# A macaron block on eight cores: one score pass with transposed probabilities, and layer norm in two column halves

## The diff under test

Layer norm: `emit_stats` and `emit_apply` become one `emit_statsapply`, which loads, squares and sums the blocks in two halves of 1024 tokens, and applies chunks 0 and 1 piece by piece between the squares of the second half, chunks 2 and 3 afterwards. The row broadcasts get two sets of buffers in place of one.

Heads: there is one score pass, query-major, over four PSUM banks. ScalarE takes the exponential of each chunk with the chunk's own maximum and its row sum; VectorE combines the chunks' factors and denominators in small operations of up to four columns and scales each chunk; TensorE transposes the probabilities in squares of 128 x 128 by products with the identity, into two banks, ScalarE copies them out, and the context product reads them with the columns above the diagonal left off. The key-major pass, its triangle mask `triT`, the ones-row and ones-matrix products, and the reciprocals of 128 x 512 are gone. Query projection and rotation stand at the start of each head, in one PSUM bank, and ScalarE copies the queries where VectorE did. The context block is copied, not multiplied.

```diff
+        def apply_piece(c, d):
+            if st["pend"]:
+                ve.wait_ge(ns.sYa.sem, ya0 + st["nya"])
+                st["pend"] = False
+            if c not in started:
+                ve.wait_ge(ns.sBce.sem, bce0 + 2 * (c + 1))
+                started.add(c)
+            off = d * 2048 + c * 512
+            ns.ve_edge(ve, ve.tensor_tensor(Dn[:, D_SPARE:D_SPARE + 512],
+                                            A[:, off:off + 512],
+                                            mb_m(c), op=AluOpType.subtract))
+            i = ve.tensor_tensor(A[:, off:off + 512], Dn[:, D_SPARE:D_SPARE + 512],
+                                 mb_r(c), op=AluOpType.mult)
+            if d == DBLK - 1:
+                ns.sYa.inc(i)
+                st["nya"] += 1
+                st["pend"] = True
+            else:
+                ns.ve_edge(ve, i)
+
+        for ix, (cp, d) in enumerate(TL):
+            ns.pA.wait(ve, pa0 + ix)
+            if ix >= 2:
+                ve.wait_ge(ns.sSqf.sem, sqf0 + ix - 1)
+            slot = D_SQ + (ix % 2) * 1024
+            ns.sSq.inc(ve.tensor_tensor(Dn[:, slot:slot + 1024],
+                                        A[:, d * 2048 + cp * 1024:d * 2048 + (cp + 1) * 1024],
+                                        A[:, d * 2048 + cp * 1024:d * 2048 + (cp + 1) * 1024],
+                                        op=AluOpType.mult))
+            if cp == 1:
+                apply_piece(0, d)
+                apply_piece(1, d)
+            if d == DBLK - 1:
+                fin_smalls(2 * cp)
+                fin_smalls(2 * cp + 1)
+        for d in range(DBLK):
+            apply_piece(2, d)
+            apply_piece(3, d)
...
-                te.matmul(sl[:, 0:512], A[:, kf(h) + tau * 128:kf(h) + (tau + 1) * 128],
-                          A[:, qf(h) + J * 512:qf(h) + (J + 1) * 512],
-                          start=True, stop=False)
...
-                ns.sMM.inc(te.matmul(sl[:, 0:512], ns.onesr_bf[:], nrow(gj),
-                                     start=False, stop=True))
...
-                i2 = te.matmul(MB[gj % 2][:, 0:512], ns.onesm_bf[:], pts(GT),
-                               start=(tau == 0), stop=(tau == 4 * J + 3))
...
+            def emit_tp(i):
+                te.wait_ge(ns.sVe.sem, hb_ve + ve_nrm(i, len(_chunks(i)) - 1))
+                g_lo = _cg(i - 1) if i > 0 else 0
+                ng = (i + 4) // 4
+                for gi in range(ng):
+                    gg = g_lo + gi
+                    pb = ns.pbA if gg % 2 == 0 else ns.pbB
+                    if gg >= 2:
+                        te.wait_ge(ns.sEv.sem, hb_ev + ev_g(gg - 2))
+                    elif h > 0:
+                        te.wait_ge(ns.sEv.sem, B(h - 1, ev0, D_EV) + ev_g(_cg(NT - 1) - 2 + gg))
+                    m = min(4, i + 1 - 4 * gi)
+                    for mi in range(m):
+                        tau = 4 * gi + mi
+                        mmi = te.matmul(pb[:, mi * 128:(mi + 1) * 128],
+                                        A[:, pr(h, i) + tau * 128:pr(h, i) + (tau + 1) * 128],
+                                        ns.ident_bf[:], start=True, stop=True)
+                    ns.sMM2.inc(mmi)
+
+            def emit_pv(J):
+                te.wait_ge(ns.sEv.sem, hb_ev + ev_g(_cg(4 * J + 3) - 1))
+                te.wait_ge(ns.sEv.sem, hb_ev + 12)
+                if h > 0 or J > 0:
+                    te.wait_ge(ns.sRES.sem, hb_res + J)
+                for tau in range(4 * J + 4):
+                    c0 = max(0, tau - 4 * J) * 128
+                    i = te.matmul(CTX[:, c0:512] if CTX is not ns.pbD else ns.pbD[:, c0:512],
+                                  A[:, vv(h) + tau * 128:vv(h) + (tau + 1) * 128],
+                                  A[:, A_PT + tau * 512 + c0:A_PT + (tau + 1) * 512],
+                                  start=(tau == 0), stop=(tau == 4 * J + 3))
+                ns.sMM.inc(i)
+
+            for i in range(NT):
+                chs = _chunks(i)
+                for k, (kc, N) in enumerate(chs):
+                    seq = _CS[i] + k
+                    gseq = h * D_G + seq
+                    diag = (k == len(chs) - 1)
+                    if gseq >= 4:
+                        te.wait_ge(ns.sG.sem, g0 + gseq - 3)
+                    mmi = te.matmul(SLOT[gseq % 4][:, 0:N],
+                                    A[:, qf(h) + i * 128:qf(h) + (i + 1) * 128],
+                                    A[:, kf(h) + kc:kf(h) + kc + N],
+                                    start=True, stop=not diag)
+                    if diag:
+                        off = i * 128 - kc
+                        mmi = te.matmul(SLOT[gseq % 4][:, off:off + 128], ns.ident_bf[:],
+                                        ns.tri_sb[:], start=False, stop=True)
+                    ns.sMM.inc(mmi)
+                j = i - 2
+                if j >= 0:
+                    emit_tp(j)
+                    if j % 4 == 3:
+                        emit_pv(j // 4)
+            emit_tp(NT - 2)
+            emit_tp(NT - 1)
+            emit_pv(3)
...
+            def emit_alpha(i):
+                par = i % 2
+                nc = len(_chunks(i))
+                se.wait_ge(ns.sVs.sem, hb_vs + vs_idx[("ms", i)])
+                ns.sSc.inc(se.activation(ns.lgf[:, L_AL + par * 4:L_AL + par * 4 + nc],
+                                         ns.lgf[:, L_NM + par * 4:L_NM + par * 4 + nc],
+                                         AF.Exp, bias=ns.lgf[:, L_NMS + par:L_NMS + par + 1],
+                                         scale=-1.0))
+
+            def emit_evacs(i):
+                J = i // 4
+                cb = i - 4 * J
+                g_lo = _cg(i - 1) if i > 0 else 0
+                ng = (i + 4) // 4
+                if J > 0:
+                    se.wait_ge(ns.sMM.sem, hb_mm + mm_idx[("pv", J - 1)])
+                elif h > 0:
+                    se.wait_ge(ns.sMM.sem, B(h - 1, mm0, D_MM) + mm_idx[("pv", 3)])
+                for gi in range(ng):
+                    gg = g_lo + gi
+                    pb = ns.pbA if gg % 2 == 0 else ns.pbB
+                    se.wait_ge(ns.sMM2.sem, hb_mm2 + 4 + gg + 1)
+                    m = min(4, i + 1 - 4 * gi)
+                    base = A_PT + 4 * gi * 512 + cb * 128
+                    if m > 1:
+                        dst = A[:, base:base + m * 512].rearrange("p (t x) -> p t x", x=512)[:, :, 0:128]
+                        srcp = pb[:, 0:m * 128].rearrange("p (t x) -> p t x", x=128)
+                    else:
+                        dst = A[:, base:base + 128]
+                        srcp = pb[:, 0:128]
+                    ns.sEv.inc(se.copy(dst, srcp))
+
+            for i in range(NT):
+                par = i % 2
+                for k, (kc, N) in enumerate(_chunks(i)):
+                    seq = _CS[i] + k
+                    se.wait_ge(ns.sVs.sem, hb_vs + vs_idx[("mx", i, k)])
+                    gt = 16 * h + i
+                    if gt >= 4:
+                        pi, ph = (gt - 4) % 16, (gt - 4) // 16
+                        se.wait_ge(ns.sMM2.sem, B(ph, mm20, D_MM2) + mm2_tp_last(pi))
+                    if gt >= 2:
+                        pi, ph = (gt - 2) % 16, (gt - 2) // 16
+                        se.wait_ge(ns.sVe.sem, B(ph, ve0, D_VE) + ve_nrm(pi, 0))
+                    ns.sG.inc(se.activation(A[:, pr(h, i) + kc:pr(h, i) + kc + N],
+                                            SLOT[(h * D_G + seq) % 4][:, 0:N], AF.Exp,
+                                            bias=ns.lgf[:, L_NM + par * 4 + k:L_NM + par * 4 + k + 1],
+                                            scale=1.0,
+                                            accum_out=ns.lgf[:, L_DEN + par * 4 + k:L_DEN + par * 4 + k + 1]))
+                emit_alpha(i)
+                if i - 2 >= 0:
+                    emit_evacs(i - 2)
+            emit_evacs(NT - 2)
+            emit_evacs(NT - 1)
...
+            def emit_fin(i):
+                par = i % 2
+                nc = len(_chunks(i))
+                ve.wait_ge(ns.sG.sem, hb_g + g_exp(i, nc - 1))
+                ve.wait_ge(ns.sSc.sem, hb_sc + i + 1)
+                ns.ve_edge(ve, ve.tensor_tensor(ns.lgf[:, L_TS + par * 4:L_TS + par * 4 + nc],
+                                                ns.lgf[:, L_AL + par * 4:L_AL + par * 4 + nc],
+                                                ns.lgf[:, L_DEN + par * 4:L_DEN + par * 4 + nc],
+                                                op=AluOpType.mult))
+                ns.ve_edge(ve, ve.reduce_sum(ns.lgf[:, L_DS + par:L_DS + par + 1],
+                                             ns.lgf[:, L_TS + par * 4:L_TS + par * 4 + nc], axis=AX))
+                ns.ve_edge(ve, ve.reciprocal(ns.lgf[:, L_RD + par:L_RD + par + 1],
+                                             ns.lgf[:, L_DS + par:L_DS + par + 1]))
+                ns.ve_edge(ve, ve.tensor_scalar(ns.lgf[:, L_SC + par * 4:L_SC + par * 4 + nc],
```

(130 more changed lines are left out.)

372 lines of the change are left out of this document (77 added, 295 removed).

## What the kernel has to compute

```python
def layernorm(x):
    m = mean(x, -1); v = var(x, -1)
    return (x - m) / sqrt(v + 1e-5)

q = rmsnorm(x @ wq_a.T) @ wq_b.T          # 32 heads x (64 plain + 64 rotary)
kv = rmsnorm(ckv) @ wkv_b.T               # 32 heads x (64 keys + 128 values)
scores = einsum('bqhd,bkhd->bhqk', q_full, k_full) * softmax_scale
scores = where(causal, scores, finfo.min)
attn = softmax(scores, -1)
out = einsum('bhqk,bkhd->bqhd', attn, v) @ wo.T

x = x + 0.5 * ffn(layernorm(x))
x = x + attention(layernorm(x))
x = x + 0.5 * ffn(layernorm(x))
```

## Where the time went without the edit

| | before |
|---|---|
| time, median of 3 runs | 9735.62 us (9549.33 to 10100.65) |
| time of the profiled execution | 9549.33 us |
| its span, slowest core | 9547.8 us |
| PE busy | 7060.3 us (74%) |
| PEld busy | 2494.2 us (26%) |
| DVE busy | 2463.4 us (26%) |
| ACT busy | 1089.3 us (11%) |
| mean granted TensorE clock, slowest core | 0.755 |

### One profiled run, no edit

One profiled execution on the slowest core, in us unless ns is written; L12 is line 12 of the kernel. 1 busy time (PEld: TensorE's weight loads), 2 busy tenths in 40 slices (PEclk: granted clock), 3 DMA queues, 4 the chain that ended last, 5 costly groups with the idle time before them and its releaser, 6 DMA issues.

```text
span 9547.8 us, 77626 instructions; the slowest of 8 cores (9499.5 to 9547.8 us)
## 1 busy us (share of the span) xinstructions
PE 7060.3 (74%) x25940; PEld 2494.2 (26%) x25940; DVE 2463.4 (26%) x4413; ACT 1089.3 (11%) x1846; POOL 222.3 (2%) x423
## 2 busy tenths in 40 slices
PE   3399993766777777777777777777677787439999
PEld 1144440321221222222212222222133333114444
DVE  3400014113333333333333333333200000341000
ACT  0000000001222122122222222221200000000000
POOL 0000000000000000000000000000000000000000
PEclk7699997876666666666666666666688898869999
DMA  5056653110000000000000000000143333403433
GB/s 80 0 138 145 150 140 62 31 28 13 5 7 7 5 7 6 7 7 5 7 7 5 7 7 5 7 6 7 43 104 83 88 81 83 87 0 94 113 109 108
DMA packets 205068, 453.74 MB, mean 48 GB/s; under 512 B 27601, under 2 KB 49490, under 8 KB 204306
## 3 DMA queue, kind: packets, MB, share of 16 engines
q0 software_dynamic: 59840, 177.65, 10.6%
q1 hardware_dynamic: 135634, 237.57, 8.5%
q10 hardware_dynamic: 9216, 33.56, 1.3%
HBM read 440.44 MB, written 152.31 MB: 62 GB/s over the span
## 4 chain that ended last, share of the span: by engine, by line
PE 67%; DVE 17%; DMA 7%; issue 6%; ACT 2%; DVEq 1%; SPq 0%; POOL 0%; ACTq 0%; POOLq 0%
PE scores L586 9%; DVE lgf L1375 5%; PE scores L1479 5%; PE pbA L1297 4%; PE scores L1278 4%; DVE Cf L1362 4%; PE scores L1270 4%; PE pbD L1285 3%; DMA Ff<-fw_wo 2%; PE pbC L1183 2%; PE pbA L586 2%; PE pbB L1285 2%; PE pbD L586 2%; PE pbB L586 2%; PE pbC L586 2%
## 5 line engine op out<-in xcount | busy, mean ns | idle before, releaser
L1375 DVE TENSOR_REDUCE lgf<-scores 128x1 f32<-128x512 f32 (+3 forms) x1280 | 733.3, 607 | 2124.9 <-PE scores L1236 1559.6
L1236 PE MATMUL scores<-A 128*128 128x512 bf16 (+3 forms) x1280 | 517.9, 444 | 569.9 <-DVE lgf L1375 567.6
L586 PE MATMUL scores<-A,Ff 128*128 128x512 bf16 x4096 | 889.3, 379 | 0.0
L1324 ACT ACTIVATE A<-scores 128x512 bf16<-128x512 f32 x896 | 534.8, 597 | 1207.3 <-PE scores L1278 1207.1
L1297 PE MATMUL pbA<-A 128*128 128x512 bf16 x1280 | 666.1, 520 | 7.9 <-DVE ctxstg L1366 7.4
L1479 PE MATMUL scores<-A,Ff 128*128 128x512 bf16 x2048 | 476.6, 398 | 130.0 <-DMA Ff<-fw_wo 130.0
L1270 PE MATMUL scores<-A 128*128 128x512 bf16 x896 | 512.0, 571 | 31.1 <-ACT Ff L1316 31.1
L586 PEld LDWEIGHTS scores<-A,Ff 128*128 128x128 bf16 x4096 | 400.8, 98 | 483.3
L1278 PE MATMUL scores<-Ff,onesr_bf 1*128 1x512 bf16 x896 | 488.5, 545 | 0.0
L1285 PE MATMUL pbD<-A,onesm_bf 128*128 128x512 bf16 x768 | 387.0, 504 | 0.2 <-ACT A L1324 0.2
L1204 PE MATMUL pbC<-A 128*64 128x512 bf16 x256 | 132.1, 619 | 313.5 <-DVE A L1348 232.8
(11 more groups left out here) (239 smaller groups left out, 7292.5 us busy)
## 6 DMA issues: line engine op xcount, KB each, us to landing
Cf<-x0t SPq DMA_DIRECT2D x128, 256.0 KB, 3.8
Ff<-fw_base POOLq DMA_DIRECT2D x64, 512.0 KB, 7.0
basebf<-Ff POOLq DMA_DIRECT2D x64, 512.0 KB, 4.7
x1t<-Cf SPq DMA_DIRECT2D x128, 256.0 KB, 6.0
Cf<-x1t SPq DMA_DIRECT2D x128, 256.0 KB, 3.2
Ff<-fw_wo POOLq DMA_DIRECT2D x64, 512.0 KB, 8.4
x2t<-Cf SPq DMA_DIRECT2D x128, 256.0 KB, 3.1
Cf<-x2t SPq DMA_DIRECT2D x128, 256.0 KB, 3.2
```

The source lines that it names most:

```text
L586: i = te.matmul(banks[c] if ob % 2 else banks[c][:, 0:512], Ff[:, (si % 2) * 2048 + k * 128:(si % 2) * 2048 + (k + 1) * 128], A[:, dglob * ...
L1236: mmi = te.matmul(sl[:, 0:N], A[:, qf(h) + i * 128:qf(h) + (i + 1) * 128], A[:, kf(h) + kc:kf(h) + kc + N], start=True, stop=not diag)
L1324: ns.sG.inc(se.activation(pts(GT), SBX[TSLOT[("T", h, J, tau)]][:, 0:512], AF.Exp))
L1375: ns.sVs.inc(ve.reduce_max(ns.lgf[:, L_NM + par * 4 + k:L_NM + par * 4 + k + 1], SB4[SLOTMAP[("q", h, i, k)]][:, 0:N], axis=AX, negate=True))
```

## A guess before measuring

TensorE was taken to pace the old head stage, hand-offs the new loop. 9548 less 320 (heads) and about 200 (normalisation stages) gave about 9030 us; predicted 9050, range 8600 to 9600.

## Timing with the edit

The kernel now needs 9.4% less time.

The changed kernel is faster: 8816.28 us, median of 14 runs (8652.71 to 8961.14), against 9739.74 us (9523.34 to 10156.03). The ratio is 0.9056, with a 95% interval of 0.901 to 0.9103. The forecast was 9050 us.

A forecast was written before the change was run, and what follows sets the result against it.

The forecast's parts named there:

- That TensorE paces the head stage: Head stage before the change: TensorE sets the pace, busy 757.64 of 1000 us at a granted clock of 0.64.
- The columns, counted as equal: Head stage: dropping the key-major score pass, ones-row and denominator products cuts TensorE's columns from about 140,000 to 83,000 a head.
- The length of the new head: Changed head: loop with context products 82 us, tail 11, projections and rotation about 42; sum 135 us, 320 us saved in all.
- The reciprocals: Head stage: four reciprocals of 3.36 us a head are gone; no separate saving was given for them.
- The layer norms: Three normalisation stages: half the apply moves under the second half of a load of about 160 us, saving 60 to 70 each.
- The strongest way to the other side: Head loop: the chain from maximum to transpose does not overlap; head 158 us, kernel about 9,780 us, slower; slower given 0.14.

## Afterwards

### Why the prediction was right in direction and too small

The forecast was 9050 us, 5% faster: 320 us from the head stage and 200 us from the layer norms. Measured were 864 us in the head stage and 31 us outside it. The range (8600 to 9600) holds the time because the second error took back a part of the first, and that is luck: 9548 less 864 and the 200 us forecast of the layer norms would have been 8484 us, below the range.

**That TensorE paces the head stage** was right. It was busy 111 of 146.5 us a head; the change leaves 64 of 119.5. The main cause of the gain is this work taken off TensorE in the head stage, 47 us a head, and the dearest part of it in the kernel before were the 40 products a head with the row of ones, which bring the maximum into the scores. Taking those alone out of the kernel before brought a head to 115.3 us, which gains more than the whole change does; giving them 128 rows in place of one, with all work left, brought it to 123.0 us, and TensorE's granted clock from 0.64 to 0.74. In a tile of 128 keys and 512 queries in the kernel before, their weights load only as they start, the starts around them stand 0.53 to 0.57 us apart and not 0.43, and the tile runs at 1.2 GHz; a tile of the kernel with 128 rows ran at 2.4 GHz, its starts 0.215 us apart. The Trainium skill, page "TensorE: Matmul & The Clock Gate", section "What's actually happening", says that the clock is released by how busy the array has been; the trace agrees as far as the two levels are there; which of them was granted changed with nothing but the form of these products, although TensorE counted as busy in both. The page's 426.7 and 215.7 ns between starts of 512 columns (section "Wait — 56ns, not 53.3ns?") are the 0.43 and 0.215 us seen here. The second score pass was never taken out alone, so how the 27 us a head divide among the products that went stays open.

**The columns, counted as equal** (140,000 to 83,000 a head) was a step that the runs did not bear out. With 32 of the 40 denominator products out, a head took 146.8 us as before, at a clock of 0.59; the forecast, which had the clock of 0.64 before it, never asked which products kept it there. The changed kernel's own clock of 0.62 shows that its gain is less work at a low clock, not a higher clock: TensorE is idle there 46% of the time. Put back into the changed kernel, one-row products cost 9.2 to 9.8 us a head, at a clock of 0.57 to 0.59, and 128-row ones 3.6, at 0.69. So 40 products of this form were worth 31.2 us a head where TensorE is busy most of the time, and a third of that in the looser kernel.

**The length of the new head** was the term of the sum that was mis-sized: 135 us forecast (82 loop, 11 tail, 42 projections), 119.5 measured (66, 15, 38). The forecast's own parts of the projections, 12 for the queries, 10 for the rotation and 17 for keys and values, add up to 39 and not to 42, so they were right, and the sum should have been 132. Nearly all of the error is the loop. Of rows with four chunks the forecast had 6.8 us; the last two of a head start 5.9 us apart (4067.7 and 4073.6 us). The forecast put the exponential, the factor, two copies, transposes and the next scores in line behind the minimum. In the trace three of the four exponentials are under way or done when the maxima end, so a part of that line overlaps; VectorE is busy 44 of the loop's 66 us, ScalarE 39, so much of the waiting for hand-offs is still there.

**The reciprocals**, four of 3.36 us a head, were named as gone but not priced. Replaced by copies in the kernel before, they gave about 7 us a head (8.2 on the slowest core), or 220 us in all. Whether this gain overlaps with that of the one-row products was not tried, so the two are not to be added; how much of the 27 us it carries in the changed kernel was not tried.

**The layer norms** were the second mis-sized term: 60 to 70 us a stage forecast, 9, 19 and 6 measured. What is left behind the loads came as forecast: two of four chunks are applied while the second half loads, and the rest takes 89 us and no longer 178. But the two halves of the load take 208 us where the whole took 127. The first half is slow by its loads, cut to 1024 columns and still two in flight: 94 us at 86 GB/s, where the first layer norm before moved 128 GB/s. With four in flight it took 62 us at 143 GB/s, and the kernel about 100 us less. The second half, 114 us with two in flight and 109 with four, is slow by VectorE: squares and two pieces of applying come every 2.85 us, 91 us for 32 half blocks. That is the step that failed: the forecast took the load as about 160 us, so that half of the applying would fit beneath 80 us of it; the load is 127 us, half of it 64, and VectorE needs more than that.

**The strongest way to the other side**, a head of 158 us by a chain without overlap, did not come near; what is plainly serial is the 38 us of projections and much of the 15 us of tail.

### What to carry to other kernels

Before counting columns, look at which products the granted clock is low beside: a product with one row in a dense stretch can cost more than its time (31.2 us a head for 22 us of work here), and giving it all 128 rows, with zeros in the weights, is the first thing to try. When a load is cut into halves, try twice the number in flight, and compare the half's time with the work that is to hide beneath it. In a loop over three engines, charge a hand-off only where the next engine is truly idle at that moment.

### What the runs showed of the hardware that was not expected

- Products of one row held down the clock of a stretch. The same 40 products a head moved the head stage's clock from 0.64 to 0.74 in the kernel before when given 128 rows; put into the changed kernel, such products left it at 0.57 with one row and at 0.69 with 128. Whether the extra 0.10 to 0.14 us between starts around such a product or its single row does it was not separated.
- Added work can raise the clock: 40 products of 128 rows a head, put into the changed kernel with TensorE idle 46% of the time, took it from 0.62 to 0.69, and cost 3.6 us a head.
- The weights of a one-row product were loaded as it started (4093.03 and 4093.04 us), those of a 128-row one a product ahead (4151.25 and 4151.46). The Trainium skill, page "TensorE: Matmul & The Clock Gate", section "Step-by-step: what each phase is for", says that a load is pulled ahead of running products if the row groups do not conflict or if it goes to the background buffer; in the tiles shown it was pulled ahead between full products and neither for a one-row product nor for the one behind it.
- Work taken from TensorE gave nothing at all in one run: with 32 denominator products, 16,384 columns a head, left out of the kernel before, the clock fell from 0.64 to 0.59 and a head took 146.8 us as before.
- In the first layer norm two half-size loads in flight (128x1024) moved 86 GB/s, two full-size ones 128, four half-size ones 143.
